# First mixture by tiles: weights split by ScalarE and VectorE, two registers, the comparison at a tile's own result, and all gatherings ahead of the first tile

### Which function is being tuned?

```python
def _L0_ffn_ref(x, Wr, br, W1, b1, W2, b2):
    xf = x.reshape(-1, D)
    logits = xf @ Wr.T + br
    expert_idx = jnp.argmax(logits, axis=-1)
    h = jax.nn.relu(jnp.einsum('td,efd->etf', xf, W1) + b1[:, None, :])
    y = jnp.einsum('etf,edf->etd', h, W2) + b2[:, None, :]
    out = y[expert_idx, jnp.arange(xf.shape[0])]
    return out.reshape(B, S, D)
```

### What does the change do?

- W1 and W2: the high part (a copy to float16) moves from GpSimd to ScalarE, the low part (a subtraction) to VectorE. The splits of W1 stand at the end of the cell part, those of W2 on ScalarE after the copies of the rows and on VectorE between and behind the picks. GpSimd keeps the clearings; four of them wait for the splits of W2.
- The experts of 15 tiles are packed by VectorE, three bits each, into two integers; TensorE reads two registers in place of 15 and takes each expert by shift and mask.
- All four gatherings come ahead of the first tile.
- The comparison PUT of tile i comes right after the low part of that tile's own result, and no longer two tiles ahead; the preparations for later stages ("late") are spread over other tiles.

```diff
--- before.py
+++ after.py
@@ -193,18 +193,18 @@
         XNH, XNL = (CF[:].rearrange("p b s -> p (b s)")[:, at:at + 512].bitcast(fp16).rearrange("p (b s) -> p b s", b=NB)
                     for at in (0, 512))
         XQT = sb("XQT", [128, NB, D], fp16)
-        TRI, STEP, SLOT = XQT[:, 0:2, :], QX[:, 0].rearrange("p j s -> p (j s)"), REC[:, 0:16]
-        B1S = REC[:, 16:16 + 4 * TILES]
+        TRI, STEP, SLOT = XQT[:, 0:2, :], QX[:, 0].rearrange("p j s -> p (j s)"), REC[:, 0:32]
+        B1S = REC[:, 32:32 + 4 * TILES]
         YH, YL = ATH, ATL
 
         def small(at, a, b):
             return piece(7680 + at, a * b).rearrange("p (a b) -> p a b", b=b)
 
         R_OVER, R_LESS, R_SUM, R_RANK, R_OWN = (small(64 * i, 8, 8) for i in range(5))
-        R_TILE = small(320, TILES, E0)
-        R_N, R_AT, R_POS = (piece(7680 + 440 + 8 * i, 8) for i in range(3))
-        R_EX, R_EXF = (piece(7680 + 464 + 16 * i, TILES) for i in range(2))
-        R_EXI = piece(7680 + 496, TILES, i32)
+        R_TILE = small(320, 16, E0)
+        R_N, R_AT, R_POS = (piece(7680 + 448 + 8 * i, 8) for i in range(3))
+        R_EX, R_EXF = (piece(7680 + 472 + 16 * i, 16) for i in range(2))
+        R_SUM8, R_EXI = piece(7680 + 504, 2), piece(7680 + 506, 2, i32)
         R_OH = piece(7168, TILES * E0).rearrange("p (t e) -> p t e", e=E0)
         R_B1 = piece(6656, 4 * TILES * E0).rearrange("p (t c e) -> p t c e", c=4, e=E0)
 
@@ -278,21 +278,16 @@
         def quarter(q):
             return slice(2 * q, 2 * q + 2)
 
-        def w1_pool(pool, q):
-            pool.wait_ge(sem(f"ld_w{q // 2}"), 16)
-            hi, lo = (w[:, quarter(q), :].rearrange("p e n -> p (e n)") for w in (W1H, W1L))
-            src = WSTAGE[:, 1024 * q:1024 * q + 1024]
-            pool.tensor_copy(hi, src).then_inc(sem("s_w"), 1)
-            pool.wait_ge(sem("s_w"), 2 * q + 1)
-            pool.tensor_tensor(lo, src, hi, ALU.subtract).then_inc(sem("s_w"), 1)
-
-        def w2_pool(pool, q):
-            pool.wait_ge(sem(f"ld_w{q // 2}"), 32)
-            hi, lo = (w[:, quarter(q), :].rearrange("p e n -> p (e n)") for w in (W2H, W2L))
-            src = WSTAGE[:, 1024 * q:1024 * q + 1024]
-            pool.tensor_copy(hi, src).then_inc(sem("s_w"), 1)
-            pool.wait_ge(sem("s_w"), 8 + 2 * q + 1)
-            pool.tensor_tensor(lo, src, hi, ALU.subtract).then_inc(sem("s_w"), 1)
+        def weights_act(act, n, q):
+
+            act.wait_ge(sem(f"ld_w{q // 2}"), 16 * n + 16)
+            hi = (W1H, W2H)[n][:, quarter(q), :].rearrange("p e n -> p (e n)")
+            act.activation(hi, WSTAGE[:, 1024 * q:1024 * q + 1024], ACT.Copy).then_inc(sem("s_w_high"), 1)
+
+        def weights_dve(dve, n, q):
+            dve.wait_ge(sem("s_w_high"), 4 * n + q + 1)
+            hi, lo = (w[:, quarter(q), :].rearrange("p e n -> p (e n)") for w in ((W1H, W1L), (W2H, W2L))[n])
+            dve.tensor_tensor(lo, WSTAGE[:, 1024 * q:1024 * q + 1024], hi, ALU.subtract).then_inc(sem("s_w"), 1)
 
         def context_act(act):
             act.wait_ge(sem("ld_ctxt"), 16)
@@ -780,7 +775,11 @@
                     decay_act(act, 2 * b + 3)
                 if b >= 4:
                     next_act(act, b - 4)
+            weights_act(act, 0, 0)
+            weights_act(act, 0, 1)
             next_act(act, NB - 4)
+            weights_act(act, 0, 2)
+            weights_act(act, 0, 3)
             next_act(act, NB - 3)
             t5_act(act)
             next_act(act, NB - 2)
@@ -801,12 +800,15 @@
             next_dve(dve, NB - 3)
             heads_dve(dve, NB - 1)
             next_dve(dve, NB - 2)
+            weights_dve(dve, 0, 0)
+            weights_dve(dve, 0, 1)
             next_dve(dve, NB - 1)
+            weights_dve(dve, 0, 2)
+            weights_dve(dve, 0, 3)
 
         def mlstm_pool(pool):
             pool.wait_ge(sem("n_exp"), 1)
             pool.tensor_scalar(ENT, ENT, 1e-6, None, ALU.add).then_inc(sem("n_eps"), 1)
-            w1_pool(pool, 3)
             pool_zeros(pool, 5)
             for b in range(NB):
                 heads_pool(pool, b)
@@ -1213,7 +1215,7 @@
                 step(2 * i + 1, 1, i)
 
         ROUTED = 2 * NB + 2
-        EXPERTS, DIAGONAL = ROUTED + 11, ROUTED + 12
+        EXPERTS, DIAGONAL = ROUTED + 13, ROUTED + 14
         GATHER = ((2, 3), (4, 5), (6, 7), (6, 7))
 
         def part(c):
@@ -1221,7 +1223,7 @@
 
         def moe0_sp(sp):
             for q in range(2):
-                sp.wait_ge(sem("s_w"), 4 * q + 4)
+                sp.wait_ge(sem("s_w"), 2 * q + 2)
                 sp.dma_start(WSTAGE[:, 2048 * q:2048 * q + 2048], t["down0"][:, 2048 * q:2048 * q + 2048])\
                     .then_inc(sem(f"ld_w{q}"), 16)
             sp.wait_ge(sem("s_gathered"), 6)
@@ -1272,16 +1274,18 @@
             step(dve.tensor_tensor(R_OWN, R_RANK, CW[:, :, 0:E0], ALU.mult))
             step(dve.tensor_reduce(R_POS, R_OWN, AX, ALU.add))
             dve.wait_ge(sem("ld_late"), 16 * len(LATE))
-            step(dve.tensor_tensor(R_TILE, over(R_AT, TILES), along(SLOT[:, 0:TILES], E0), ALU.is_lt))
+            step(dve.tensor_tensor(R_TILE, over(R_AT, 16), along(SLOT[:, 0:16], E0), ALU.is_lt))
             step(dve.tensor_reduce(R_EX, R_TILE, AX, ALU.add))
-            dve.tensor_scalar(R_EXI, R_EX, -1.0, None, ALU.add).then_inc(sem("r0_step"), 1)
+            step(dve.scalar_tensor_tensor(R_EXF, R_EX, -1.0, SLOT[:, 16:32], ALU.add, ALU.mult))
+            step(dve.tensor_reduce(R_SUM8, R_EXF.rearrange("p (g t) -> p g t", g=2), AX, ALU.add))
+            dve.tensor_copy(R_EXI, R_SUM8).then_inc(sem("r0_step"), 1)
             assert at[0] == EXPERTS - 1
 
         def bias_dve(dve):
 
             dve.tensor_scalar(R_EXF, R_EX, -1.0, None, ALU.add).then_inc(sem("r0_step"), 1)
             dve.wait_ge(sem("r0_step"), DIAGONAL + 1)
-            dve.tensor_tensor(R_OH, over(IOTA[:], TILES), along(R_EXF, E0), ALU.is_equal).then_inc(sem("r0_step"), 1)
+            dve.tensor_tensor(R_OH, over(IOTA[:], TILES), along(R_EXF[:, 0:TILES], E0), ALU.is_equal).then_inc(sem("r0_step"), 1)
             dve.wait_ge(sem("r0_step"), DIAGONAL + 2)
             for t0 in range(0, TILES, 5):
                 b1 = B1[:].rearrange("p (e c) -> p c e", c=4).unsqueeze(1).to_broadcast([128, 5, 4, E0])
@@ -1352,7 +1356,7 @@
 
             pe.wait_ge(sem("s_rows"), 2 * (i // 4 + 1))
             if i == 0:
-                pe.wait_ge(sem("s_w"), 8)
+                pe.wait_ge(sem("s_w"), 4)
             if i >= 2:
                 pe.wait_ge(sem("s_relu"), 4 * (i - 1))
             s = slice(128 * i, 128 * i + 128)
@@ -1384,7 +1388,7 @@
 
             pe.wait_ge(sem("s_low"), i + 1)
             if i == 0:
-                pe.wait_ge(sem("s_w"), 16)
+                pe.wait_ge(sem("s_w"), 8)
                 pe.wait_ge(sem("s_rows"), 4)
             if i >= 2:
                 pe.wait_ge(sem("s_y_low"), i - 1)
@@ -1430,21 +1434,20 @@
             route_turn_pe(pe, 0)
             fill_pe(pe, 4, 12)
             pe.wait_ge(sem("r0_step"), EXPERTS)
-            ex = [pe.value_load(R_EXI[0:1, i:i + 1], min_val=0, max_val=E0 - 1) for i in range(TILES)]
+            eights = [pe.value_load(R_EXI[0:1, g:g + 1], min_val=0, max_val=8 ** 8 - 1) for g in range(2)]
+            ex = [(eights[i // 8] >> (3 * (i % 8))) & 7 for i in range(TILES)]
             gather_pe(pe, 0)
             place_pe(pe)
-            gather_pe(pe, 1)
+            for c in (1, 2, 3):
+                gather_pe(pe, c)
             tile_up_pe(pe, 0, ex[0])
             tile_up_pe(pe, 1, ex[1])
-            gather_pe(pe, 2)
             for i in range(TILES):
                 tile_down_pe(pe, i, ex[i])
                 if i >= 2:
                     tile_scatter_pe(pe, i - 2)
                 if i + 2 < TILES:
                     tile_up_pe(pe, i + 2, ex[i + 2])
-                if i == 1:
-                    gather_pe(pe, 3)
             proj_pe(pe, 0, "k", 0)
             tile_scatter_pe(pe, TILES - 2)
             proj_pe(pe, 0, "k", 1)
@@ -1452,20 +1455,22 @@
 
         def moe0_act(act):
             rows_act(act)
+            for q in range(4):
+                weights_act(act, 1, q)
             act.wait_ge(sem("ld_late"), 16 * len(LATE))
             route_turn_act(act, 0)
             gather_act(act, 0)
             place_act(act)
-            gather_act(act, 1)
+            for c in (1, 2, 3):
+                gather_act(act, c)
             tile_relu_act(act, 0)
             tile_relu_act(act, 1)
-            gather_act(act, 2)
             for i in range(TILES):
                 tile_y_act(act, i)
                 if i + 2 < TILES:
                     tile_relu_act(act, i + 2)
-                if i == 1:
-                    gather_act(act, 3)
+
+        LATE_AT = (0, 1, 3, 5, 6, 8, 10)
 
         def moe0_dve(dve):
             rows_dve(dve)
@@ -1473,21 +1478,21 @@
             pick_dve(dve, 0)
             diag_dve(dve)
             pick_dve(dve, 1)
+            weights_dve(dve, 1, 0)
```

(26 more changed lines are left out.)

### Where does the old version spend its time?

The page is one execution under the profiler, slowest core; times in us unless marked ns, Lnnn a source line. Parts: engine busy times, 40 slices in busy tenths (PEclk is TensorE's granted clock), DMA queues, the critical chain, the costliest instruction groups (busy, mean ns, idle before and its releaser), DMA issues.

```text
span 675.4 us, 16297 instructions
## 1 busy us (share of the span) xinstructions
PE 568.0 (84%) x5385; PEld 289.1 (43%) x5385; DVE 527.3 (78%) x1125; ACT 331.5 (49%) x659; POOL 274.0 (41%) x480
## 2 busy tenths in 40 slices
PE   3596479778698678996899999999999778996997
PEld 2242136665266334553344444444344334554443
DVE  6795954637688896885779999999999796675897
ACT  4474027555456353343345555555555564333654
POOL 4768900001038505877224444444444110225362
PEclk9699779999889999998799999999999999998999
DMA  9310001003200000000256666666666300000110
GB/s 323 115 61 1 0 1 65 3 2 84 62 3 3 1 0 3 2 2 2 54 125 183 167 179 172 167 181 169 171 175 170 95 1 1 3 2 13 42 53 35
DMA packets 34752, 48.88 MB, mean 72 GB/s; under 512 B 6860, under 2 KB 26904, under 8 KB 34056
## 3 DMA queue, kind: packets, MB, share of 16 engines
q1 hardware_dynamic: 34264, 47.39, 25.3%
q10 hardware_dynamic: 432, 0.73, 0.3%
HBM read 47.28 MB, written 0.82 MB: 71 GB/s over the span
## 4 chain that ended last, share of the span: by engine, by line
PE 43%; DVE 41%; ACT 6%; issue 4%; POOL 4%; DMA 1%; DVEq 0%; ACTq 0%; SPq 0%; POOLq 0%
PE PS L226 29%; DVE PS L1054 8%; DVE SHARED L1203 4%; DVE SHARED L1690 4%; PE PS L1922 2%; PE PS L1338 2%; DVE PS L1067 2%; ACT SHARED L1003 2%; ACT SHARED L1032 2%; PE PS L1928 2%; DVE MB L1816 2%; PE PS L1794 2%; DVE PS L1816 2%; DVE STAT L386 1%; DVE REC L1936 1%
## 5 line engine op out<-in xcount | busy, mean ns | idle before, releaser
L226 PE MATMUL PS<-XH,UH 128*128 128x512 f16 x232 | 91.1, 393 | 5.3 <-DVE PS L1054 3.3
L1032 ACT ACTIVATE SHARED<-PS 128x512 f16<-128x512 f32 x96 | 57.1, 597 | 72.6 <-DVE PS L1067 67.9
L226 PE MATMUL PS<-XL,UH 128*128 128x512 f16 x232 | 90.4, 390 | 0.0
L226 PE MATMUL PS<-XH,UL 128*128 128x512 f16 x232 | 90.0, 388 | 0.0
L1903 ACT ACTIVATE SHARED<-PS 128x512 f32<-128x512 f32 x96 | 52.1, 594 | 64.0 <-PE PS L226 48.8
L226 PE MATMUL PS<-SHARED,DNH 128*128 128x512 f16 x232 | 69.0, 379 | 4.6 <-DVE SHARED L1203 4.6
L961 POOL CAST DNH<-DF 128x128 f16<-128x128 f32 x58 | 19.6, 337 | 119.1 <-DMA DF<-in_down 92.6
L1203 DVE TENSOR_TENSOR SHARED<-PS,SHARED 128x512 f16<-128x512 f32 x96 | 62.1, 686 | 6.8 <-ACT SHARED L1032 3.4
L1003 ACT ACTIVATE SHARED<-PS 128x512 f32<-128x512 f32 x96 | 57.2, 597 | 20.0 <-PE PS L226 15.0
L1067 DVE TENSOR_TENSOR PS<-PS,SHARED 128x512 f32<-128x512 f32 x92 | 59.7, 694 | 3.8
L1054 DVE TENSOR_TENSOR PS<-SHARED,PS 128x1024 f32<-128x1024 f32 x46 | 56.6, 1230 | 6.7 <-PE PS L226 0.7
(11 more groups left out here) (332 smaller groups left out, 1299.8 us busy)
## 6 DMA issues: line engine op xcount, KB each, us to landing
SHARED<-w_rows_dram SPq DMA_DIRECT2D x31, 384.0 KB, 3.6
SHARED<-w_rows_dram SPq DMA_DIRECT2D x30, 256.0 KB, 3.8
UF<-in_up SPq DMA_DIRECT2D x58, 128.0 KB, 3.3
SHARED<-w_rows_dram SPq DMA_DIRECT2D x31, 128.0 KB, 2.7
DF<-in_down SPq DMA_DIRECT2D x58, 64.0 KB, 3.0
V<-in_up SPq DMA_DIRECT2D x2, 1024.0 KB, 9.4
V<-in_down SPq DMA_DIRECT2D x2, 1024.0 KB, 5.1
SHARED<-t_values_dram SPq DMA_DIRECT2D x2, 1024.0 KB, 10.6
```

Of the source, the lines that this page charges most:

```text
L226: last = pe.matmul(dst, l, r, start=start and i == 0, stop=stop and i == len(pairs) - 1)
L1032: act.activation(HHI[:, u, hf, :], bank(4 + hf) if m == 1 else HF[:, hf, :], ACT.Copy).then_inc(sem("e_high"), 1)
```

### How long did it take before?

| what | value |
|---|---|
| median of 3 runs | 675.7 us |
| the profiled execution's own time | 677.23 us |
| its span in the profile | 675.4 us |
| PE busy over the span | 568.0 us (84%) |
| DVE busy over the span | 527.3 us (78%) |
| ACT busy over the span | 331.5 us (49%) |
| POOL busy over the span | 274.0 us (41%) |
| POOL, splits of W1, three quarters | 14.79 to 24.8 us |
| POOL, split of the fourth quarter of W1 | 29.39 to 32.6 us |
| POOL, splits of W2 | 63.58 to 77.3 us |
| POOL, clearing of buffers | 77.37 to 84.3 us |
| ACT, idle before the normalised rows at 57.88 and 61.04 us | 2.93 and 2.67 us |
| DVE, idle before 59.82 and before 64.75 us | 2.14 and 4.42 us |
| PE, tile stage: comparisons PUT on DVE begin at | 112.20, 115.69, 119.30, 122.84 us |

### What did the forecast say?

Bound first by VectorE's routing and TensorE's wait behind it, then each tile's round trip. Terms -4 -12 +6 -5 -6 = -21 us, less 2 us of that gain for clock and late preparations, gave 657 us, range 648 to 667.

### What happened to the run time?

Change in run time: -3.4%.

The kernel after takes 654.63 us (median of 4 runs, 653.7 to 655.05), the kernel before beside it 677.93 (median of 4, 675.07 to 680.52; three of the four are those behind the 675.7 us that the forecast started from). The ratio is 0.9655, 95% interval [0.9604, 0.9707]: 3.4% faster. The profiled execution of after took 655.05 us with a span of 653.2, that of before had a span of 675.4: 22.2 us less.

What follows compares the result with a forecast made beforehand.

Steps and rivals of the forecast that it cites:

- 5 + 6: Tile stage: 5 us less from the gathering taken out of the middle, 6 us less over 13 tiles from the comparison moved.
- the 12 us: Routing up to the first gathering: it begins about 12 us sooner, after about 77.5 us instead of 89.33.
- Register reads: TensorE before the first gathering: the 10.08 us are fifteen reads of 0.67 us; two leave about 1.4, plus about 1 unpacking.
- GpSimd beside VectorE in the routing: Routing on VectorE: without GpSimd's splits and clearings beside it, the index comes about 5 us sooner, even with two more steps.
- GpSimd beside VectorE in the cell part: VectorE's chain in the cell part: the same slowness beside GpSimd lies there, about 4 us to gain.
- the 0.94 us kind: Cell part on VectorE: a 128x128 product taking 0.94 us, the row cited for the 4 us term.
- The splits of W1 fall into idle time: Splits of W1, moved off GpSimd: they fall into idle time; no cost was put on them.
- its own two terms, 3 and 4 x 1.4: Ahead of the first tile: fourth gathering about 3 us, VectorE's W2 splits 4 x 1.4 us; 6 us given back.
- returns about 5 us: Tile stage: the gathering taken out of the middle, with its wait, gives about 5 us gain.
- The period of a tile: Steady tile loop: 3.57 us a tile falls to 3.1 with the comparison off the way, 6 us less over 13 tiles.
- The 2 us taken off for a lower clock and late preparations: Deduction of 2 us from the summed 21 us gain, for a lower clock and late preparations in the loop.
- The feared rival: Gap not reads; weight addresses cost 0.6 us more a tile, eight splits 11 us on VectorE: 684 us; slower by over 1%: 0.02.

### Why was the prediction right in sum, and where its steps were off?

The forecast was 657 us (648 to 667), the time is 654.63. The main cause of the gain lies in two places, as forecast: from GpSimd's last step of the cell part to the first gathering 13.65 us pass for 25.69 before, 12.0 less, because VectorE does the routing without GpSimd's work beside it and TensorE reads two registers and not fifteen; and in the loop of tiles a tile takes 2.75 us for 3.55, 9.6 less over 12 tiles, because TensorE no longer waits for VectorE's comparison. By the trace the forecast's terms came out as 4.5 us less (4 forecast) in the cell part, 12.0 less (12) up to the first gathering, 5.0 more (6) up to the first multiplication down and 9.8 less (5 + 6) in the tile stage. So the 12 us were right in size, and the other terms owe part of their fit to errors that cancel. What each part is worth, put back alone into the kernel after (654.6 us):

- Register reads. The prediction took the 10.08 us between the ready expert index and the first gathering for fifteen register reads of 0.67 us on TensorE, and left about 2.4 us for two reads and the unpacking. With fifteen reads the kernel took 662.4 us, 7.8 more, and the gap was 10.05 us again, with nothing shown that TensorE waited for. With two reads the gathering starts 0.05 us behind the picks that it needs, so reads and unpacking cost nothing that is seen; they fit into the 2.15 us between index and gathering.
- GpSimd beside VectorE in the routing. Forecast: eight picks from 6.04 to 2.2 us, the index 5 us sooner and, with the reads, the first gathering 12 us sooner. Measured: 2.19 us; from GpSimd's last step of the cell part to the index 11.5 us for 15.6 (4.1 less), to the gathering 13.65 for 25.69 (12.0 less). With the splits of W2 alone back on GpSimd, and its clearings behind them, the kernel took 663.0 us, 8.3 more: 5.2 us of the delay came beside the splits and 3.4 in the picks, beside clearings alone. What the splits did fits the Trainium skill, "SBUF — State Buffer", section "Who interferes with whom": a VectorE instruction with two SBUF inputs contends with a GpSimd instruction that reads SBUF, and whichever has the shared ports first blocks the other for its whole length. The trace agrees: subtractions of 128x512 that read two SBUF tensors took 1.6 us each instead of 0.65 while GpSimd split.
- GpSimd beside VectorE in the cell part, forecast at 4 us, was mis-sized: the chain of VectorE there is 7.3 us shorter, since the two scans fell from 2.30 to 0.42 us and a scaled product from 2.23 to 0.35. The prediction had priced only the 0.94 us kind.
- "The splits of W1 fall into idle time" was wrong. VectorE was idle, but GpSimd was on the chain at the end of the cell part, and two of its steps of 128x1 took 2.18 and 1.89 us beside VectorE's splits instead of 0.27: the lead, which had grown to 8.1 us, fell by 3.5. Cell part and its end together are 4.5 us, close to the 4 forecast by two errors that cancel. With the splits of W1 alone back on GpSimd the kernel took 657.8 us, 3.1 more, and the index came 4.6 later.
- The gatherings ahead of the first tile. The prediction gave back 6 us for the fourth gathering and VectorE's splits of W2 (its own two terms, 3 and 4 x 1.4, add up to 8.6, and it does not say why it took 6), and gained 5 from the gathering out of the middle: in sum nearly neutral. The stretch from first gathering to first multiplication down did grow by 5.0 us (14.6 to 19.6). But with third and fourth gathering back behind the first multiplications the kernel took 651.7 us (649.26 to 655.67), 2.9 less, though its slowest time lies above those of the kernel after: by the trace the first multiplication down came 4.7 us sooner, 0.3 of it through a higher clock ahead of the change, and the tile stage grew by only 2.0 us. The gatherings that stand ahead keep the first hidden layers from being made while VectorE still picks and splits. The step that failed is "returns about 5 us": the gathering in the middle took about 2 us there.
- The period of a tile, forecast to fall from 3.57 to 3.1 us for 6 us, fell to 2.75, with TensorE busy 97% of the stage. With the comparison alone back two tiles ahead, late preparations behind the low part, a tile took 3.54 us and the kernel 664.2, 9.6 more. The mechanism was right, the size too small: once the comparison is off the way only TensorE's own 2.73 us a tile are left. With the gathering priced too high and the loop too low, the tile stage as a whole is 9.8 us shorter (53.9 to 44.0) for the 11 forecast.
- The 2 us taken off for a lower clock and late preparations: in the first tiles the granted clock fell to 0.57 for 4 us, which is 1.7 us of full clock, and the late preparations are not on the chain of waits.
- The feared rival, that unpacked indices make each weight address dearer on TensorE and eight splits load VectorE's chain, for 684 us, did not happen: 40 matmuls with their addresses ran in 2.75 us a tile.

The parts overlap: 7.8 + 3.1 + 8.3 + 9.6 - 2.9 = 25.9 us, the gain is 23.3 by the medians and 22.2 by the spans. By the trace some 4 us are common to reads and picks: before, the slow picks (until 85.2) ran beside the reads (until 89.3), so either alone would have held the gathering back. No kernel with both put back was run.

### What carries over to other kernels?

Two engines that share a way to memory are one resource: moving work off GpSimd shortens VectorE's chain even where GpSimd was idle enough, and the moved work slows GpSimd in turn, so put it where neither is on the chain. Reads of registers do not show as busy; a gap that ends in "issue", or in a releaser that the engine's program doesn't wait for, may be a row of them, and packing small integers into one word buys them back. In a software pipeline an instruction that waits for the tail of one tile must not stand in the queue ahead of the one that feeds the next; work that fits between can then be hidden as well.

### What did the runs show of the hardware that was not expected?

- Fifteen register reads on TensorE in a row took 10.05 us in one kernel and 10.08 in another, 0.67 us each on average. What a single one takes no run shows: the two of the kernel after are hidden behind picks, within 2.15 us together with shifts and masks.
- GpSimd's step of 128x1 was not let in between two consecutive VectorE subtractions of 128x1024: begun 0.19 us after the first, it ended 0.04 us after the second (2.18 us; 1.89 in the second pair).
- A VectorE scan of 128x128 takes 0.42 us alone and took 1.14 us beside a copy of 1.10 us on GpSimd and 2.30 beside a subtraction of 2.12: it ended with what stood beside it. The slowdown of one line is no measure; the length of the stretch is.
- Clearing by GpSimd, which reads nothing, also slowed the float16 picks of VectorE (5.58 us for eight, most of it beside clearings at 75.7 to 80.3, for 2.18 alone). The Trainium skill, "SBUF — State Buffer", section "Who interferes with whom", has VectorE contend with GpSimd in its 2-port modes whatever GpSimd does; these rows fit that, but don't show the mode.
